# Row sums moved into the evictions, squares on ScalarE, and a new order of the steps

### Which function is being tuned?

```python
h = einsum('btc,dc->btd', ewma_both_ways(x), W) + b        # x: 16 x 128 x 750, h: 16 x 750 x 256
n = (h - mean(h)) / sqrt(var(h) + 1e-5)                    # the first norm, over 256
h = h + attn(n)                                            # two layers of a scan over time, with a class row
n = (h - mean(h)) / sqrt(var(h) + 1e-5)                    # the second norm
shared = (silu(n @ sg.T) * (n @ su.T)) @ sd.T
combine = weights of 4 of 16 experts, from 2 of 4 groups   # from sigmoid(n @ router.T)
routed = sum over e of ((silu(n @ gate[e]) * (n @ up[e])) * combine[e]) @ down[e]
h = h + shared + routed
```

### Which lines change?

For pairs 1 to 7 the eviction of `tok`, and for all pairs that of `y`, becomes two halves of 256 columns that also sum their row (`accum_out`). ScalarE squares each row of 256 with the row's sum as its bias, `(sum - 256 h)^2`, and sums that, so 256^3 times the variance comes out. One small operation then replaces the seven of `variances`. Pair 0's first norm stays as it was. The lower halves of the routed weights move from GpSimd to VectorE, as `routed_low`. Ticks of many steps change, and so do the numbers of filler products. The diff leaves out most changes of ticks in `CHAIN` and `EARLY`, and the names of semaphores.

```diff
 CHAIN = (
     ("ewma", 0, dict(SP=-32.5, DVE=-33.5, POOL=-29.0, ACT=-29.5)),
     ("ewma_back", 0, dict(DVE=-32.0)),
-    ("ewma", 1, dict(SP=-27.0, DVE=-28.0, POOL=-27.0, ACT=-27.0)),
+    ("ewma", 1, dict(SP=-27.0, DVE=-29.5, POOL=-27.0, ACT=-27.0)),
     ("tok", 0, dict(PE=-28.0, DVE=-27.5)),
     ("tok", 1, dict(PE=-27.5, DVE=-27.5)),
+    ("ln1_sq", 0, dict(ACT=-26.5)),
     ("tok", 2, dict(PE=-26.5, DVE=-26.5)),
...
-    ("ewma_back", 1, dict(DVE=-27.5)),
+    ("ewma_back", 1, dict(DVE=-28.5)),
...
-    (-17.9, "shared", 0),
+    (-15.9, "shared", 0),
-    (-14.4, "fold", 4),
-    (2.4, "routed", 0),
-    (4.9, "routed", 1),
+    (-16.4, "fold", 4),
-    (7.4, "routed", 2),
-    (10.9, "routed", 3),
-    (11.4, "routed", 4),
-    (11.4, "routed", 5),
+    (0.4, "routed", 0),
+    (1.4, "routed", 1),
+    (2.4, "routed", 2),
+    (10.9, "routed", 3),
+    (11.4, "routed", 4),
+    (11.4, "routed", 5),
+    (1.6, "routed_low", 0),
+    (2.6, "routed_low", 1),
+    (3.6, "routed_low", 2),
+    (24.4, "routed_low", 3),
+    (27.4, "routed_low", 4),
+    (27.4, "routed_low", 5),
...
+    ("ln1_sq", 1, dict(ACT=-25.0)),
+    ("ln1_sq", 2, dict(ACT=-24.0)),
+    ("ln2_sq", 0, dict(ACT=-4.5)),
+    ("ln2_sq", 1, dict(ACT=-4.0)),
+    ("ln2_sq", 2, dict(ACT=-0.5)),
...
 WARM = {
     (0, "tok", 0): 8,
-    (0, "carry", 0): 75,
+    (0, "carry", 0): 65,
     (0, "class_row", 0): 58,
     (0, "y", (0, 0)): 13,
-    (0, "y", (2, 0)): 22,
-    (1, "tok", 2): 8,
-    (1, "y", (0, 0)): 36,
-    (2, "tok", 1): 44,
+    (0, "y", (2, 0)): 17,
+    (1, "y", (0, 0)): 26,
+    (2, "tok", 1): 34,
     (2, "tok", 2): 5,
 }
-BESIDE = ((0, "y", (2, 0)), (1, "tok", 2), (2, "tok", 1), (2, "tok", 2))
+BESIDE = ((0, "y", (2, 0)), (2, "tok", 1), (2, "tok", 2))
 
 WARM_TOKW = (6, 5, 0)
-WARM_UP = {(0, 6): 20, (0, 11): 42, (1, 11): 12}
+WARM_UP = {(0, 6): 16, (0, 11): 20, (1, 11): 12}
...
-        stats = [sb(f"stats{n + 1}", [TP, w, 6]) for n, w in enumerate(WIDE)]
-        halves = [sb(f"halves{n + 1}", [TP, w, 2]) for n, w in enumerate(WIDE)]
-        mv = [sb(f"mv{n + 1}", [TP, w, 2]) for n, w in enumerate(WIDE)]
+
+        stats = sb("stats1", [TP, NJ, 6])
+        halves = sb("halves1", [TP, NJ, 2])
+        mv = sb("mv1", [TP, NJ, 2])
+
+        hsum = [sb(f"hsum{n + 1}", [TP, NJ]) for n in range(2)]
+        hsq = [sb(f"hsq{n + 1}", [TP, NJ]) for n in range(2)]
+        var = [sb(f"var{n + 1}", [TP, w]) for n, w in enumerate(WIDE)]
         rstd = [sb(f"rstd{n + 1}", [TP, w]) for n, w in enumerate(WIDE)]
         rstd_rows = sb("rstd_rows", [NJ, TP])
...
             def prepare(what, n):
-                if what == "routed":
-                    hi_p, lo_p = routed_parts[n]
-                    pool.wait_ge(S["routed_hi"], n + 1)
-                    inc(pool.tensor_tensor(lo_p, lo_p.bitcast(F32), hi_p.bitcast(F32), ALU.subtract), "routed_lo")
+                pass
...
                 elif step == "ln1_part":
                     j = slice(PARTS[arg], PARTS[arg + 1])
-                    wait(pool, "aggr1", NAGGR * (arg + 1))
-                    inc(pool.tensor_tensor(rstd[0][:, j], mv[0][:, j, 1], mhalf[:, j], ALU.pow), "rstd1")
+                    wait(pool, "aggr0", 7 * (arg + 1))
+                    inc(pool.tensor_tensor(rstd[0][:, j], mv[:, j, 1], mhalf[:, j], ALU.pow), "rstd1")
                 elif step == "ln1_stats":
-                    wait(pool, "aggr1", NAGGR * (pair + NPART))
+                    wait(pool, "aggr1", pair)
                     if pair == 1:
                         wait(pool, "rstd_row_mm", NT)
                     else:
                         wait(pool, "rstd_mm", pair - 1)
-                    inc(pool.tensor_tensor(rstd[0][:], mv[0][:, :, 1], mhalf[:], ALU.pow), "rstd1")
+                    inc(pool.tensor_tensor(rstd[0][:], var[0][:], mhalf[:], ALU.pow), "rstd1")
                 elif step == "ln2_stats":
-                    wait(pool, "aggr2", NAGGR * (NT * pair + arg + 1))
+                    wait(pool, "aggr2", (NT * pair + arg + 1))
                     wait(pool, "xn2", NT * pair + arg)
-                    inc(pool.tensor_tensor(rstd[1][:], mv[1][:, :, 1], mhalf[:, 0:SUB], ALU.pow), "rstd2")
+                    inc(pool.tensor_tensor(rstd[1][:], var[1][:], mhalf[:, 0:SUB], ALU.pow), "rstd2")
                 elif step == "list":
                     wait(pool, "entries", pair + 1)
...
+                elif step in ("ln1_sq", "ln2_sq"):
+                    n = int(step[2]) - 1
+                    wait(act, ("tok_ev", "y_ev")[n], 6 * pair + 2 * arg + 2)
+                    wait(act, ("aggr1", "aggr2")[n], (pair - 1, NT * (pair - 1) + arg + 1)[n])
+
+                    if n == 0:
+                        wait(act, "ew_lo_done", 2 * pair + 1)
+                    else:
+                        wait(act, f"list_st{arg}", 16 * SUB * pair)
+                        wait(act, "x2t_mm", 6 * (pair - 1) + 2 * arg + 2)
+                    for j in range(arg * SUB, (arg + 1) * SUB):
+                        if n == 0:
+                            wait(act, "sq1", NJ * (pair - 1) + j)
+                        last = act.activation(records[:, j, 0:D] if n else fw[0:TP, 0:D], h_of[pair % 2][:, j, :], ACT.Square,
+                                              bias=hsum[n][:, j:j + 1], scale=-float(D), accum_out=hsq[n][:, j:j + 1])
+                        if n == 0:
+                            inc(last, "sq1")
+                    if n == 1:
+                        inc(last, "sq2")
...
+                elif what == "routed_low":
+                    hi_p, lo_p = routed_parts[n]
+                    dve.wait_ge(S["routed_hi"], n + 1)
+                    inc(dve.tensor_tensor(lo_p, lo_p.bitcast(F32), hi_p.bitcast(F32), ALU.subtract), "routed_lo")
...
+            def variance(out_, sq, a):
+
+                inc(dve.tensor_scalar(out_, sq, 1.0 / (D * D * D), EPS, ALU.mult, ALU.add), a)
...
                     hv = h_of[pair % 2][:, 2 * arg:2 * arg + 2, :]
-                    inc(dve.tensor_tensor(hv, ch(step, arg, pair)[0:TP, :].rearrange("p (j d) -> p j d", d=D),
-                                          tokb_bc[:, :].unsqueeze(1).broadcast_to([TP, 2, D]), ALU.add), "tok_ev")
-                    wait(dve, "tok_ev", 6 * pair + arg + 1)
-                    for j in range(2):
-                        inc(dve.bn_stats(stats[0][:, 2 * arg + j, :], hv[:, j, :]), "st1")
+                    if pair == 0:
+                        inc(dve.tensor_tensor(hv, ch(step, arg, pair)[0:TP, :].rearrange("p (j d) -> p j d", d=D),
+                                              tokb_bc[:, :].unsqueeze(1).broadcast_to([TP, 2, D]), ALU.add), "tok_ev")
+                        wait(dve, "tok_ev", arg + 1)
+                        for j in range(2):
+                            inc(dve.bn_stats(stats[:, 2 * arg + j, :], hv[:, j, :]), "st1")
+                    else:
+                        wait(dve, "sq1", NJ * (pair - 2) + 2 * arg + 2)
+                        for j in range(2):
+                            last = dve.scalar_tensor_tensor(hv[:, j, :], ch(step, arg, pair)[0:TP, j * D:(j + 1) * D], 1.0,
+                                                            tokb_bc[:], ALU.mult, ALU.add,
+                                                            accum_out=hsum[0][:, 2 * arg + j:2 * arg + j + 1])
+                        inc(last, "tok_ev")
                 elif step in ("ln1_stats", "ln2_stats"):
-                    n = int(step[2]) - 1
-                    if n == 0:
-                        done = pair + NPART - 1
-                        wait(dve, "st1", NJ * (pair + 1))
-                        wait(dve, "rstd1", done)
+                    if step == "ln1_stats":
+                        wait(dve, "sq1", NJ * pair)
+                        wait(dve, "rstd1", pair + NPART - 1)
+                        variance(var[0][:], hsq[0][:], "aggr1")
                     else:
-                        done = NT * pair + arg
-                        wait(dve, "st2", SUB * (done + 1))
-                        wait(dve, "xn2", done)
-                    variances(stats[n], halves[n], mv[n], f"aggr{n + 1}", NAGGR * done)
+                        wait(dve, "sq2", NT * pair + arg + 1)
+                        wait(dve, "rstd2", NT * pair + arg)
+                        variance(var[1][:], hsq[1][:, arg * SUB:(arg + 1) * SUB], "aggr2")
                 elif step == "ln1_part":
                     j = slice(PARTS[arg], PARTS[arg + 1])
                     wait(dve, "st1", PARTS[arg + 1])
-                    variances(stats[0][:, j, :], halves[0][:, j, :], mv[0][:, j, :], "aggr1", NAGGR * arg)
+                    variances(stats[:, j, :], halves[:, j, :], mv[:, j, :], "aggr0", 7 * arg)
                 elif step == "ln2_norm":
                     wait(dve, "rstd2", 3 * pair + arg + 1)
-                    inc(dve.scalar_tensor_tensor(nmr[:], mv[1][:, :, 0], -1.0, rstd[1][:], ALU.mult, ALU.mult), "nmr")
```

(141 more changed lines are left out.)

### What did one profiled run look like?

How to read it: one execution, slowest core, us unless ns; L and a number is a source line. 1 busy time by engine, 2 the same in 40 slices (tenths; PEclk the granted TensorE clock), 3 DMA queues, 4 the chain that set the end, 5 groups by cost and what they waited for, 6 DMA issues and landing times.

```text
span 1281.3 us, 25554 instructions
## 1 busy us (share of the span) xinstructions
PE 1204.0 (94%) x7874; PEld 1090.0 (85%) x7874; DVE 920.8 (72%) x2361; ACT 557.6 (44%) x913; POOL 403.4 (31%) x282
## 2 busy tenths in 40 slices
PE   6899888988999989998999899998999999999997
PEld 6778777777998889988988799978998899899997
DVE  7775979689668984789678985799578745644453
ACT  2624632552455434563366335553366343223332
POOL 2032172043312623144402423153302431262323
PEclk8978988998999999999999999999999999999999
DMA  4121020122121423231221313231321321243331
GB/s 127 40 68 42 17 78 31 46 78 67 13 54 32 105 51 54 43 83 51 38 67 36 97 33 54 43 98 39 54 48 41 88 35 39 56 108 58 54 53 18
DMA packets 88291, 71.53 MB, mean 56 GB/s; under 512 B 39671, under 2 KB 82848, under 8 KB 88168
## 3 DMA queue, kind: packets, MB, share of 16 engines
q1 hardware_dynamic: 58832, 43.30, 12.4%
q0 software_dynamic: 26832, 26.06, 12.3%
q10 hardware_dynamic: 2504, 0.55, 0.2%
HBM read 31.36 MB, written 39.34 MB: 55 GB/s over the span
## 4 chain that ended last, share of the span: by engine, by line
PE 67%; DVE 21%; issue 6%; ACT 3%; POOL 2%; DMA 0%; DVEq 0%; POOLq 0%; ACTq 0%
PE gu_ps L1798 18%; PE gu_ps L1767 14%; PE d_ps L1874 10%; PE d_ps L1855 8%; PE ch_ps L1744 3%; PE ch_ps L1842 3%; PE ch_ps L1834 1%; DVE h L1532 1%; DVE h L1264 1%; PE ch_ps L1670 1%; PE ch_ps L1730 1%; PE ch_ps L1688 1%; DVE stats L1270 1%; PE ch_ps L1700 1%; DVE gu_ps L1521 1%
## 5 line engine op out<-in xcount | busy, mean ns | idle before, releaser
L853 POOL DMA_INDIRECT out_dram<-block_rows,entry x99 | 158.1, 1597 | 323.6 <-ACT block_rows L1013 303.2
L1798 PE MATMUL gu_ps<-gu_hi,bx_hi 128*128 x792 | 234.9, 297 | 3.6 <-issue 3.6
L1001 ACT ACTIVATE hid<-gu_ps 128x512 f32<-128x512 f32 (+1 forms) x195 | 115.2, 593 | 270.7 <-PE gu_ps L1798 172.7
L1798 PE MATMUL gu_ps<-gu_lo,bx_hi 128*128 x792 | 225.5, 285 | 0.0
L1798 PE MATMUL gu_ps<-gu_hi,bx_lo 128*128 x792 | 225.1, 284 | 0.0
L834 POOL DMA_INDIRECT lists<-records,pos x96 | 126.4, 1317 | 191.3 <-DVE pos L1429 165.8
L1855 PE MATMUL d_ps<-down,hid 128*125 128x256 f32 x768 | 182.6, 381 | 0.0
L1798 PEld LDWEIGHTS gu_ps<-gu_hi,bx_hi 128*128 128x128 f32 x792 | 151.6, 191 | 9.4 <-issue 8.6
L1855 PEld LDWEIGHTS d_ps<-down,hid 128*125 128x125 f32 x768 | 139.1, 188 | 18.5 <-issue 0.3
L1798 PEld LDWEIGHTS gu_ps<-gu_hi,bx_lo 128*128 128x128 f32 x792 | 151.7, 192 | 0.8
L1798 PEld LDWEIGHTS gu_ps<-gu_lo,bx_hi 128*128 128x128 f32 x792 | 151.2, 191 | 0.0
(11 more groups left out here) (290 smaller groups left out, 2928.0 us busy)
## 6 DMA issues: line engine op xcount, KB each, us to landing
block_rows<-lists SPq DMA_DIRECT2D x99, 128.0 KB, 2.9
out_dram<-h SPq DMA_DIRECT2D x24, 500.0 KB
t<-rstd_scratch SPq DMA_DIRECT2D x21, 250.0 KB, 5.0
x_in<-in_x_dram SPq DMA_DIRECT2D x8, 375.0 KB, 7.6
zt<-in_x_dram SPq DMA_DIRECT2D x7, 375.0 KB, 3.8
entry<-lists SPq DMA_DIRECT2D x99, 8.0 KB, 2.6
out_dram<-block_rows,entry POOLq DMA_INDIRECT x99, 3.9
lists<-records,pos POOLq DMA_INDIRECT x96, 4.2
```

The costliest lines, as they stand in the source:

```text
L853: pool.indirect_dma_start(out=out_rows[0:there, :], out_offset=bass.IndirectOffsetOnAxis(entry[n % UE][:, ID:ID + 1].bitcast(U32), 0), in_ ...
L1001: inc(act.activation(hid[g % 4][:, 0:n], gu_ps[:, 2 * (g % 2), 0:n], ACT.Silu), "silu_done")
L1798: last = pe.matmul(gu_ps[:, 2 * (g % 2) + half, q * GH:(q + 1) * GH], a[n % 2][:, k, :], w[:, k, bass.ds(of, 1), half * GH:(half + 1) * GH ...
```

### What were the times without the change?

| what | value |
|---|---|
| median of 3 runs | 1284.79 us (1282.39 to 1287.78) |
| the profiled execution, and its span | 1284.94 us, 1281.3 us |
| TensorE busy | 1204.0 us (94%) |
| VectorE busy | 920.8 us (72%) |
| ScalarE busy | 557.6 us (44%) |
| GpSimd busy | 403.4 us (31%) |
| 42 filler products at 172.07 us, in the chain that ended last | 7.81 us |
| lower half of a gate or up weight on GpSimd, four of them, median | 2382 ns |

### Faster or slower?

New time over old: 0.9914, so faster.

The kernel after takes 1274.13 us (median, 1273.86 to 1274.35), beside 1284.96 us for the kernel before in the same runs: the ratio is 0.9914, with a 95% interval of 0.9895 to 0.9933. The profiled execution has a span of 1272.5 us where it had 1281.3.

What follows compares the result with a forecast made beforehand. TensorE was taken to bound the kernel, busy 136.9 of 143 us in a steady stretch. The terms summed as 1284.8 - 12 - 3 - 3 + 2 + 2 = about 1271 us; predicted 1270 us, range 1256 to 1286.

Steps and rivals of the forecast that it cites:

- The scan: Projection's first eviction: moving VectorE's scan forward ends TensorE's 2.9 us wait in about four to five pairs, 12 us.
- The unloading: VectorE, per pair: statistics and variance groups leave, some 11 us, evictions add perhaps 2; some 3 us off smaller waits.
- The start: Up to 345 us: 69 filler products leaving gain 3 us; six routed lower halves on VectorE cost 2 us.
- ScalarE: 24 squares a pair, 12 us on ScalarE; batches of 2 us ahead of some evictions TensorE waits for: 2 us lost.
- The way to the slower side: Eight pairs: squares and second norm's longer way delay hid_hi, x_hi and transposes 2 to 3 us; 1293 us; slower 0.09.

### Why the prediction held, and which of its steps did not

The forecast was 1270 us, in a range of 1256 to 1286, and 1274.1 us was measured, 10.8 us less than before. The size was about right, and the account of it was not.

**The main cause.** The kernel became faster because lighter sums on VectorE and a new order of the steps (with fewer filler products) were done together. Either alone costs time. Crossed, they measured:

| | order, fillers and engines of before | those of the change |
|---|---|---|
| old sums | 1284.96 us, ratio 1 | 1290.63 us, ratio 1.0028 |
| new sums | 1291.11 us, ratio 1.0026 | 1274.13 us, ratio 0.9914 |

Each ratio is to the kernel before in the same batch of runs, whose median lay between 1285.0 and 1287.4 us. The sums alone bring the squares and leave the scan in front of the projection's first eviction. The new order alone puts a scan and `y`'s statistics, small operations and eviction into one chain on VectorE ahead of `hid_lo` (the subtraction that frees a bank for TensorE), and four steady pairs take 578.7 us where they took 568.6. With the new sums too they take 563.0: TensorE's waits for `hid_lo` at `y`'s products fall from 6.6 to 2.2 us, and those for `y`'s eviction from 7.8 to 3.3 us, as one eviction with its statistics held VectorE for 1.39 us and now holds it for 0.69.

Of the sums, the second norm's matter most: with only these new the kernel took 1276.6 us, ratio 0.9912, and the four pairs 568.4 us. They end the wait for `hid_lo`. The wait for `y`'s eviction fell only when the first norm's were new too, and why was not looked into.

Of the order, the scans are one part, by the ratios a third to a half. With only the scans put back in the new kernel the ratio was 0.9948, 0.0034 more than with the whole change, while putting back the whole order and the fillers gave 0.0112 more. In the profiled executions the scans' part lies in the steady pairs (7.9 us), and that of the other ticks and the fillers in the start, where TensorE's 26th run of down products came at 347.9 us with the old order and at 335.0 us with the new one, both with new sums. Which of these ticks matter, and how much the fillers do, was not tried.

**The scan, forecast at 12 us off.** The mechanism was read rightly: a 1.78 us scan in front of the eviction made TensorE idle 2.89 us, and with the scan moved it idles 0.31 us. The size as a separate term failed. Moved alone in the kernel before, the scans gave nothing (ratio 1.002), since new waits of 3.6 and 3.1 us for VectorE came up one place further on. In the kernel after, putting them back raised the ratio from 0.9914 to 0.9948, 4.4 us (9 us beside 0.9878, measured in the same batch for the new kernel with only the routed lower halves on GpSimd), and made four steady pairs 7.9 us longer in the profiled executions. I had priced a wait as if the queue behind it were empty, while VectorE was busy 111 of 143 us.

**The half clock, not forecast.** Each such wait also brought 3.4 us at half clock, 1.5 us lost, four times in the four steady pairs. These went with the change. Waits (24.3 us, and 20.3 after) and half clock (6 us) would make 10 us there; 5.6 us were gained. The other 4.4 us lie between the starts of TensorE's products. Products of 256 columns that wait for nothing start 0.12 us apart, but the profile gives each a length of 0.28 us and counts a wait from its end, so a wait costs about 0.16 us more than its length. After has 44 waits of over 0.15 us in these pairs where before has 27, which makes 2.8 us. The rest is delays too short to show as a wait, some 1.7 us. So the change swaps four long waits for more short ones.

**The unloading, forecast at 3 us off the smaller waits.** This step failed most. VectorE did lose 10.1 us of work in a steady pair, and the split evictions cost nothing, at 0.69 us for both halves, where I had charged 2 us. But the smaller waits did not shrink. I had put them at some 8 us, where the list behind the two longest adds up to 11.5 us, and over the four pairs all waits but those four for the scan grew from 12.8 to 19.1 us. What the lighter sums are worth depends on the order: at the new ticks 14.6 us for both norms (ratio 1.0028 with the old sums, 0.9914 with the new), at the old ones a loss (1.0026). The forecast added the terms as if each stood alone. Its total came out near by luck: it had 1 us of gain up to about 340 us and 13 us behind, and the profiled executions show 6.4 and 2.3 us.

**The start, forecast at 1 us off in all** (3 for the fillers, 2 back for the lower halves). The profiled executions show 6.4 us, the lead at TensorE's 26th run of down products, at about 340 us. The lower halves cost nothing either way: on GpSimd again, the kernel took 1272.9 us. TensorE's waits up to that run are 41.5 us before and 42.5 after, but it spends 10.2 us less on filler products, so the 3 us for the fillers may well be the mis-sized term. That is not shown, as with the old sums at the new ticks, and the same fillers as after, the lead is gone (342.5 us beside 341.5 before) and the waits are 45.0 us. At the 12th run, at about 230 us, both kernels with the new ticks were ahead alike, 5.8 us with the new sums and 5.0 with the old. The fillers were not tried alone.

**ScalarE, forecast at 2 us lost.** Right in kind: squares of 2.0 us for four stand ahead of `hid_hi`. It showed once at its full price, 2.24 us in the last pair, where 3.3 us in all were lost. With the old sums at the new ticks, and so without squares, 2.1 us were lost there too.

**The way to the slower side** that the forecast named, squares that delay every pair by 2 to 3 us, did not come at the new ticks: the four pairs are 5.6 us faster. The kernel did become slower with the new sums and squares at the old ticks (ratio 1.0026), but the four pairs took 569.5 us, 0.9 more than before, so not by that way.

### What carries over to other kernels?

When an engine's order is fixed and it is busy three quarters of the time, the price of a wait is what is left once the work behind it has moved up, and not its length in the trace; here moving one step handed the wait to the next steps. Count the waits as well as their sum, as each costs a little more than it shows. Judge a lighter operation and a new order together, in all four combinations, before either is dropped: here each alone lost 0.3% and both together gained 0.9%. And look at the granted clock behind each wait of TensorE, since the stretch behind it can cost half as much again (1.5 us behind 2.89 here).

### What did the runs show of the hardware?

A sum that rides on an eviction was nearly free on VectorE: two halves of 256 columns out of PSUM with their accumulator reads took the 0.69 us of one eviction of 512 columns, the read itself 0.08 us. On ScalarE the read of the accumulator took 0.19 us, but a square with its read came every 0.49 us, about as often as a normalising activation of the same size without one (2.08 us for four). The first norm's squares, each of which waits for the one ahead by a semaphore, came every 0.64 us. The Trainium skill, page "VectorE: DVE Perf Modes", section "Two Vector instructions with no wait between them", says that a Vector operation with an accumulator output is two instructions, the operation and a read; the trace agrees, with rows of 0.42 and 0.08 us.

At the projection's first eviction a wait of 2.2 or 2.9 us came with 3.4 us at half clock each time, in the twelve cases of three kernels from 345 us on, and a wait of 1.0 us there (with the scan moved alone) with none, in four. It was not so regular everywhere: one wait of 2.28 us there, at 318.5 us with the new sums at the old ticks, had none. The 2.24 us wait in the last pair stands in five kernels and had such a stretch behind it in two, and of the four waits of 1.66 us for `hid_lo`, with the old sums at the new ticks, one had.

GpSimd's power of 125x4 elements depended on what ran beside it. After, 17 of 24 took 1.01 to 1.05 us and seven took 2.2 to 2.4 us, and these seven are the ones that VectorE's backward scan ran beside, for 1.4 to 1.6 us each. With the old sums at the new ticks it was the same seven; before, where no scan ran beside any, all 24 took 1.01 to 1.05 us. It was not on TensorE's path. GpSimd's times are rough in a profile.
